# Nodes of the node stages laid out four neighbours to a partition, with the activations' columns put in tile order by ScalarE

### What does this kernel compute?

```python
# layer 0: relational convolution (32 relations, 8 basis matrices)
W_rel = einsum('rb,bdf->rdf', w_comp, weight)
agg = segment_sum(h[src] * norm, etype * n_nodes + dst)      # per relation
l0 = relu(einsum('rnd,rdf->nf', agg, W_rel) + h_bias + h @ loop_weight)
x1 = layernorm(x + l0)

# layer 1: GIN with edge features
msg = x1[dst] + (edge_attr @ We + be)
agg = segment_sum(msg, src, n)
o = relu(((1 + eps) * x1 + agg) @ W1 + b1) @ W2 + b2
o = layernorm(o) * gamma + beta
out = layernorm(x1 + o)
```

### Which lines change?

Partition p of a group now holds the nodes 4p to 4p+3 of it, where it held node p of each of the four tiles; so a partition's part of a load or a store is one run in DRAM. TensorE writes the turned rows into every fourth PSUM column, so that the columns stand in the order of the nodes, in which the windows' sums are added. The Relu of ScalarE reads every fourth column and writes `act_t` tile by tile. In the second node stage the four matmuls of the nodes come first and then the four of the windows. The last group is one transfer on 84 partitions.

```diff
--- before.py
+++ after.py
@@ -57,8 +57,8 @@
     NG = -(-N // GP)
     NT = NG * T
     LAST = (NG - 1) * GP
-    LAST_T = (N - LAST) // P
-    LAST_R = N - LAST - LAST_T * P
+    LAST_P = (N - LAST) // T
+    assert LAST_P * T == N - LAST
     EG = -(-E // GP)
     ET = EG * T
     EROWS = (ET + 1) * P
@@ -412,7 +412,7 @@
 
         def rows_count(k, u, before=0):
 
-            return before + 16 * (k + 1) + 16 * last(k, u)
+            return before + 16 * (k + 1)
 
         def groups_of(u):
 
@@ -420,7 +420,7 @@
 
         def nodes2(u):
 
-            return 16 * groups_of(u) + 16 * (u == (NG - 1) % U)
+            return 16 * groups_of(u)
 
         def stored_before(k, u, before=0):
 
@@ -428,15 +428,21 @@
 
         def stored2(s):
 
-            return 16 * (NG // 2 + s)
+            return 16 * len(range(s, NG, 2))
 
         def rows_and_tiles(dram, tiles, k, u):
 
             if last(k, u):
-                mid = LAST + LAST_T * P
-                return [(tiles_of(dram[LAST:mid, :]), tiles[:, 0:LAST_T, :]),
-                        (dram[mid:N, :], tiles[0:LAST_R, LAST_T, :])]
-            return [(tiles_of(dram[bass.ds(node0(k, u), GP), :]), tiles)]
+                return [(fours_of(dram[LAST:N, :]), tiles[0:LAST_P, :, :])]
+            return [(fours_of(dram[bass.ds(node0(k, u), GP), :]), tiles)]
+
+        def nodes_of(cols, j):
+
+            return cols.rearrange("f (p j) -> f p j", j=T)[:, :, j]
+
+        def by_tile(cols):
+
+            return cols.rearrange("f (p j) -> f j p", j=T)
 
         def tiles_of(rows):
             return rows.rearrange("(j p) d -> p j d", p=P)
@@ -1350,7 +1356,7 @@
                     pe.wait_ge(nodes_loaded[u], rows_count(k, u))
                     need(pe, lhs2, i - 1)
                     for j in range(T):
-                        ins = pe.transpose(bank[0 + u % 2][:, j * P:(j + 1) * P], xin[:, u, j, :], ident[:, :])
+                        ins = pe.transpose(nodes_of(bank[0 + u % 2][:, :], j), xin[:, u, j, :], ident[:, :])
                     ins.then_inc(turned2, 1)
                 pk, pu, p, ok = node_group(k, u, 1)
                 if ok:
@@ -1424,10 +1430,11 @@
                     pe.wait_ge(nodes_loaded[pu], rows_count(pk, pu, nodes2(pu)))
                     pe.wait_ge(hot3, p + 1)
                     for j in range(T):
-                        pe.matmul(b[:, j * P:(j + 1) * P], xin[:, pu, j, :], self_diag[:, :],
-                                  start=True, stop=False, skip_group_check=True)
+                        pe.matmul(nodes_of(b[:, :], j), xin[:, pu, j, :], self_diag[:, :],
+                                  start=(j == 0), stop=False, skip_group_check=True)
+                    for j in range(T):
                         ins = pe.matmul(b[:, j * P:(j + 1) * P], mwin[:, pu, j, 0:D], hot[:, pu % 3, j, :],
-                                        start=False, stop=True, skip_group_check=True)
+                                        start=False, stop=(j == T - 1), skip_group_check=True)
                     ins.then_inc(sum3, 1)
                 pk, pu, p, ok = node_group(k, u, 2)
                 if ok:
@@ -1527,7 +1534,7 @@
                     s = pu % 2
                     need(act, back2, p - 1)
                     act.wait_ge(sum2, p + 1)
-                    act.activation(act_t[:, s, :], bank[2 + s][:, :], ACT.Relu, bias=h_bias_sb[:, 0:1])\
+                    act.activation(act_t[:, s, :].rearrange("f (j p) -> f j p", j=T), by_tile(bank[2 + s][:, :]), ACT.Relu, bias=h_bias_sb[:, 0:1])\
                         .then_inc(act2, 1)
                 pk, pu, p, ok = node_group(k, u, 4)
                 if ok:
@@ -1584,7 +1591,7 @@
                     s = pu % 2
                     need(act, o3, p - 1)
                     act.wait_ge(mid3, p + 1)
-                    act.activation(act_t[:, s, :], bank[3][:, :], ACT.Relu, bias=b1_sb[:, 0:1])\
+                    act.activation(act_t[:, s, :].rearrange("f (j p) -> f j p", j=T), by_tile(bank[3][:, :]), ACT.Relu, bias=b1_sb[:, 0:1])\
                         .then_inc(act3, 1)
                 outer, outer_ok = node_group(k, u, 15)[2:]
                 if inner_ok or outer_ok:
```

### What does the profiler show before the change?

The page is one execution under the profiler, slowest core; times in us unless marked ns, Lnnn a source line. Parts: engine busy times, 40 slices in busy tenths (PEclk is TensorE's granted clock), DMA queues, the critical chain, the costliest instruction groups (busy, mean ns, idle before and its releaser), DMA issues.

```text
span 1375.5 us, 34977 instructions
## 1 busy us (share of the span) xinstructions
PE 1242.1 (90%) x6715; PEld 836.8 (61%) x6715; DVE 1258.2 (91%) x5234; ACT 784.4 (57%) x2355; POOL 926.0 (67%) x1155
## 2 busy tenths in 40 slices
PE   1799999999999996888989996599999999999995
PEld 1544444444444444666666664488888888888874
DVE  3799999999999995999999998179999999999998
ACT  0144434434444442666666666167777777777776
POOL 3778778778787755777677700667777777777731
PEclk9899999999999998999999998599999999999997
DMA  2224343333343325999999995589899888989971
GB/s 53 59 71 87 78 91 84 79 90 78 84 92 78 84 56 134 258 265 263 264 267 265 265 258 154 130 216 237 225 231 226 224 227 225 230 230 227 233 204 60
DMA packets 450354, 229.72 MB, mean 167 GB/s; under 512 B 83198, under 2 KB 439423, under 8 KB 450304
## 3 DMA queue, kind: packets, MB, share of 16 engines
q1 hardware_dynamic: 275384, 122.53, 36.8%
q10 hardware_dynamic: 156104, 77.35, 19.3%
q0 software_dynamic: 18816, 29.33, 9.6%
HBM read 147.63 MB, written 81.46 MB: 167 GB/s over the span
## 4 chain that ended last, share of the span: by engine, by line


## 5 line engine op out<-in xcount | busy, mean ns | idle before, releaser
L1255 PE MATMUL bank<-basis_sb,xg_t 128*128 128x512 f32 x784 | 383.0, 611 | 11.1 <-DVE msgs L936 9.1
L1467 ACT ACTIVATE seeds<-bank,coef 128x128 f32<-128x128 f32 x588 | 167.0, 365 | 271.9 <-PE bank L1255 250.7
L784 POOL DMA_INDIRECT xg<-x_rows,xg x196 | 210.8, 1076 | 118.5 <-issue 101.6
L1501 ACT ACTIVATE marks<-marks,shift,rstd 128x128 f32<-128x128 f32 x588 | 256.6, 486 | 29.8 <-DVE shift L1191 24.6
L687 POOL DMA_INDIRECT xg<-in_x,src_now x196 | 201.8, 1030 | 79.6 <-POOL src_now L682 39.8
L766 POOL DMA_INDIRECT edge_rows<-edge_out,place_t x196 | 203.7, 1039 | 70.6 <-issue 59.4
L1255 PEld LDWEIGHTS bank<-basis_sb,xg_t 128*128 128x128 f32 x784 | 140.2, 192 | 147.9 <-issue 91.8
L936 DVE SCALAR_TENSOR_TENSOR msgs<-bank,coef,msgs 128x128 f32<-128x128 f32 x784 | 210.8, 335 | 0.8 <-PE bank L1255 0.8
L794 POOL TENSOR_TENSOR seeds<-marks,beta_sb 128x512 f32<-128x512 f32 x98 | 124.9, 1275 | 114.7 <-DVE shift L1191 107.9
L1072 DVE SCALAR_TENSOR_TENSOR marks<-count_up,group_start,marks 128x512 f32<-128x512 f32 x196 | 144.2, 736 | 18.7 <-DMA marks<-msg_rows 14.3
L1427 PEld LDWEIGHTS bank<-self_diag,marks 128*128 128x128 f32 x784 | 127.4, 193 | 46.4 <-issue 46.4
(11 more groups left out here) (170 smaller groups left out, 2364.3 us busy)
## 6 DMA issues: line engine op xcount, KB each, us to landing
marks<-msg_rows SPq DMA_DIRECT2D x392, 66.0 KB
marks<-sum_rows SPq DMA_DIRECT2D x392, 66.0 KB
marks<-in_x ACTq DMA_DIRECT2D x97, 256.0 KB
x_rows<-marks ACTq DMA_DIRECT2D x97, 256.0 KB
marks<-x_rows SPq DMA_DIRECT2D x97, 256.0 KB
out<-marks ACTq DMA_DIRECT2D x97, 256.0 KB
msg_rows<-msgs SPq DMA_DIRECT2D x49, 264.0 KB, 3.1
sum_rows<-xg SPq DMA_DIRECT2D x49, 264.0 KB, 4.1
```

Of the source, the lines that this page charges most:

```text
L784: pool.indirect_dma_start(out=m2(cu)[:, j, 0:D], out_offset=None, in_=x1_rows, in_offset=bass.IndirectOffsetOnAxis(ap=m2(cu)[:, j, D + EFR ...
L1255: pe.matmul((second_half[w] if half else first_half[j])[:, :], xg_t[:, u % 2, j * P:(j + 1) * P], basis_sb[:, 4 * half:4 * half + 4, :], s ...
L1467: ins = act.activation(seeds[:, j, b, :], first_half[j][:, b * D:(b + 1) * D], ACT.Copy, scale=coef[:, u, j, b:b + 1])
L1501: ins = act.activation(res[:, u % 2, j, :], y[:, ys, j, :], ACT.Identity, scale=rstd[:, m, 0, j:j + 1], bias=shift[:, m, 0, j:j + 1])
```

### How fast was the old version?

| | us |
|---|---|
| median of 3 runs | 1377.6 (1375.28 to 1379.28) |
| the profiled execution, its own time | 1377.3 |
| its span in the trace | 1375.5 |
| TensorE busy | 1242.1 (90%) |
| VectorE busy | 1258.2 (91%) |
| ScalarE busy | 784.4 (57%) |
| GpSimd busy | 926.0 (67%) |

### What was predicted before the run?

The prediction took VectorE to bound the first node stage and TensorE the second; 1377.6 us less 2 us from the first stage, nothing from fill or second stage, gave 1375.6 us, in a range of 1363 to 1398 us.

### Did it help?

About level: a run takes 0.29% less time than it did.

| | us |
|---|---|
| median after | 1374.0 (1372.28 to 1378.58, 22 runs) |
| median before, in the same comparison | 1378.91 (1374.93 to 1382.67, 22 runs) |
| ratio after / before | 0.9971, 95% interval 0.9964 to 0.9979 |
| the profiled execution, its own time / its span | 1373.3 / 1371.5 |

By this ratio the kernel became 4.0 us faster; the ratio is not that of the two medians, which differ by 4.9 us. In a later comparison the same two kernels stood at 0.9983 (0.9974 to 0.9992), which is 2.3 us, with medians of 1373.67 and 1375.32 us. The two intervals overlap between 0.9974 and 0.9979; "2 to 4 us" is what can be said.

A forecast was written before the change was run, and what follows sets the result against it.

The forecast's parts named there:

- VectorE, and not the full DMA engines, binds the first node stage: First node stage, middle: VectorE busy 58.64 of 60 us, DMA share 1.00; hardly anything waits for node loads.
- The stage gives back 2 us of VectorE's 7 idle ones: First node stage: lighter DMA load can return only VectorE's idle share, some 7 us of about 310; 2 us taken.
- The fill between the stages gives nothing, since it waits for gathers: Between the two node stages: the fill waits for gathers, which keep their form; gain nothing.
- The second node stage gives nothing, since TensorE is busy in all of it: Second node stage: TensorE busy 174.25 of 175 us, so 0.75 us to give; gain taken as nothing.
- The stride of 16 bytes costs TensorE and ScalarE nothing: PSUM writes and Relu reads at 16-byte stride: the sum assumes matmuls keep pace and ScalarE stays under TensorE.
- The case of 1480 us: Strided columns halve TensorE's pace: 1.06 us more per group, 104 us in second stage; at least about 1480 us; slower: 0.27.
- A Relu of twice the length: Second node stage, ScalarE: even with the 677 ns Relu twice as long, ScalarE would stay at 92%, under TensorE.

### Why was the prediction right, and where its account was off?

The kernel went from 1378.91 to 1374.0 us in one comparison (ratio 0.9971, 4.0 us) and from 1375.32 to 1373.67 us in a later one (ratio 0.9983, 2.3 us); the forecast was 2 us less. The main cause, outright: the node loads and stores of the first node stage go as one run of 2,048 bytes per partition instead of four of 512. With the longer runs alone, in both stages, the ratio was 0.9984 (0.9975 to 0.9993) and, measured a second time, 0.9988 (0.9979 to 0.9997). With the whole change in the first node stage alone it was 0.9987 (0.9978 to 0.9996). With the columns' strides, the regrouped matmuls and the last group in one transfer, but short runs, it was 0.9998 (0.9988 to 1.0008).

- "VectorE, and not the full DMA engines, binds the first node stage": right by what followed. In 60 us of mid-stage the DMA share fell from 1.00 to 0.93 at the same 266 GB/s, a drop of 7%, and the stage became shorter by only 0.7%: it took 310.97 to 311.29 us in the traces of four kernels with short runs there, and 307.81 to 309.84 us in those of five with long ones. VectorE was busy for 98% of the 60 us, before and after.
- "The stage gives back 2 us of VectorE's 7 idle ones": right in size, 2.3 us by the means of those traces (311.17 and 308.88), but the 2 us were a guess that no row priced, so the fit is in part luck, and it was not right in kind. Over the whole stage, with its start and end, VectorE was idle for some 11.7 us, and this fell to 10.9 us, by 0.8 us. The larger part, 1.5 of the 2.3 us, is busy time, which the prediction had taken as unchanged: VectorE's fell from a mean of 299.5 to 298.0 us, with overlapping instructions counted once. Its add of `xin` and PSUM took a mean of 663 to 665 ns with long runs, where it took 672 to 673 ns with short ones; 98 of them would be 0.7 to 0.9 us of it, an estimate. VectorE's largest named wait, for ScalarE's root, was 5.8 to 8.0 us over the stage in the four traces with short runs and 5.0 to 6.2 us in the five with long ones, two groups that overlap. The waits for node loads did not fall (1.8 us before, 4.2 us after, from 610 to 840 us).
- "The fill between the stages gives nothing, since it waits for gathers": off by a small term. The first gather itself waits for the last store to land. The time from the last scaling of the first stage to that gather went from 5.64 to 6.03 us down to 5.31 to 5.36 us, some 0.5 us. With short runs and the last group stored in one transfer it was 5.64 us, so about half of this is the spared transfer and half the longer runs, by one trace.
- "The second node stage gives nothing, since TensorE is busy in all of it": right. With the change there alone the ratio was 1.0004 (0.9993 to 1.0014), although the DMA share fell from 0.89 to 0.84.
- "The stride of 16 bytes costs TensorE and ScalarE nothing": right. The node matmul kept its 275 ns and the Relu its 677 ns. The case of 1480 us, strided columns at half the pace, did not come. (A Relu of twice the length would have put ScalarE at 93% of the 175 us by the rows, and not at 92%; this changes nothing.)

The sum by the traces is 2.3 us of stage and 0.5 us of hand-over, 2.8 us or 0.2%. It lies between the two measured gains. The 4 us between the spans of the first pair of traces held 1.8 us from ahead of the first add; that part was 541.1 to 544.5 us over the nine traces, and kernels with short and with long runs overlap in it.

What stays open: through which engine the longer runs shorten the stage, and how the gain divides between loads and stores: no run changed one without the other. The median issue of a store on ScalarE's queue fell from 0.39 to 0.35 us, and that of a load likewise, which is 0.08 us per group and could bring ScalarE's root forward; this is argued, not shown. A further root per group on ScalarE cost nothing that can be measured (1.0007, 0.9998 to 1.0016), but it ran beside the issue of a DMA and so leaves the length of the issue untested. Why the add became 7 to 9 ns shorter wasn't tested either; with long runs and VectorE's statistics cut to half of the columns it took 671 ns, so the run length alone does not set it.

### What carries over to other kernels?

A DMA share of 1.00 does not say that the DMA engines bind a stage: look at which engine hardly ever waits, and at what it waits for in its few idle microseconds. Here a relief of 7% in DMA share gave 0.7% of that stage and nothing that can be measured in the next one, where TensorE was busy throughout. And when a saving is to be taken from a balanced stage, count on the next limit: with VectorE's statistics taken over half of the columns its busy time in the stage fell by 20.5 us and the kernel's time by only 5.9 us (ratio 0.9957, 0.9940 to 0.9973), while its waits for its stores rose from 2.0 to 11.3 us and those for ScalarE's root from 6.5 to 11.0 us.

### What did the runs show of the hardware?

- Runs of 2,048 bytes need less DMA time per byte than runs of 512. ScalarE's queue (q10, node loads and stores) from 610 to 840 us, before and after; packets, MB, share of 16 engines:

```profile
q10 hardware_dynamic: 77058, 38.25, 57.6%
```

```profile
q10 hardware_dynamic: 20994, 38.20, 49.1%
```

  That is 1.51 points of share per MB against 1.29, or 15% less (57.6 / 38.25 against 49.1 / 38.20).

  The Trainium skill ("DMA: Bandwidth & Descriptors", section "Why small descriptors are slow (HBM only)") tells of a fixed overhead of about 3 cycles per packet beside one cycle for each 32 bytes; an estimate from it for 512 and 2,048 bytes is 19/16 against 67/64 cycles per 32 bytes, 12% less per byte. The trace has 15%.

- PSUM columns 16 bytes apart cost f32 matmuls of 128 columns nothing: a mean of 275 ns with them and without, in a stretch where TensorE is busy 174.5 of 175 us; and the Relu that reads 512 columns so kept its 677 ns.

  The Trainium skill ("PSUM — Partial Sum Buffer", section "Specifications (TRN2)") says that any non-contiguous access pattern slows matmuls significantly. For f32 the measurement here differs: with the strides alone the kernel took 0.9998 of the time (0.9988 to 1.0008). No run here shows another data type.

- The issue of a DMA of 256 KB on ScalarE's queue took a median of 0.39 us with 512 runs of 512 bytes and 0.35 us with 128 runs of 2,048 bytes (the store's line before and after; ns: shortest, median, longest).

```profile
L1519 ACTq DMA_DIRECT2D x_rows<-marks x99: 378/392/988, 551.2 to 857.0; - x99
```

```profile
L1526 ACTq DMA_DIRECT2D x_rows<-marks x98: 338/352/402, 548.7 to 852.7; - x98
```

  ScalarE can work beside the issue: in the kernel with a further root, that root of 0.28 us began at 703.55 us, and the issue of a load, 0.39 us, at 703.56 us.
